# Four-layer sequence model: setup dissolved into the first layer, and softmax attention with its split parts and contractions placed anew

### What does this kernel compute?

```python
# L0: linear attention, 8 heads (softmax of q over channels, of k over time)
# L1, L3: mamba blocks (state size 16, inner width 512); L3 on permuted tokens
# L2: softmax attention, 16 heads of 16 channels:
xn = layer_norm(x, norm_w, norm_b)
q = (xn @ q_w + q_b).reshape(Bx, Tx, H, -1)
k = (xn @ k_w + k_b).reshape(Bx, Tx, H, -1)
att = jnp.einsum('bnhl,bmhl->bnmh', q, k)
att = att + (1.0 - mask) * -1000000.0
att = jax.nn.softmax(att, axis=2)
v = ((xn @ v_w + v_b) * src_mask[:, :, None]).reshape(Bx, Tx, H, -1)
y = jnp.einsum('bnmh,bmhl->bnhl', att, v).reshape(Bx, Tx, Dx)
e = jax.nn.silu(emb) @ emb_w + emb_b            # emb: 8 x 512
scale, shift = jnp.split(e[:, None, :], 2, axis=2)
h = layer_norm(y, sb_norm_w, sb_norm_b) * (1.0 + scale) + shift
h = jax.nn.silu(h) @ out_w + out_b
return x + h
# every layer takes its own scale and shift from the same emb in this way;
# the two mamba layers take a gate from it as well
```

### What does the change do?

The setup block is gone. Its loads, splits and constants stand at the head of layer 0, after a first load of x. Scale and shift are now computed with the 8 rows of silu(emb) as the stationary operand and 512 columns of weights moving (cond_project), copied by ScalarE and turned by 8-column transposes: for layer 0 ahead of the first projection, for layers 1 and 2 in the first batch, for layer 3 and the gates in the last batch. In the softmax layer the second and third part of q, k and of the maxima are formed by GpSimd, the copy of the products (products_out) goes from VectorE to ScalarE, and each contraction stands by itself between two steps (s counts the 64 steps) where two or more stood together. Norms are cut in halves, and x is loaded three batches ahead where it was two.

```diff
                     sp.sem_clear(s)
 
 
-def setup_block(nc, io, keep, early):
-
...
-def linear_attention(nc, io, keep, early):
+def linear_attention(nc, io, keep):
...
+        COND_BANK = {"L0": ps_v[0:B, 0, :], "L1": ps_k[0:B, 0, :], "L2": ps_k[0:B, 1, :], "L3": ps_k[0:B, 0, :]}
+        GATE_BANK = ps_k[0:B, 1, :]
+
+        def turned_bank(name):
+
+            if name == "L0":
+                return ps_v[:, 1, 0:2 * DH * B]
+            i = ("L1", "L2", "L3").index(name)
+            return ps_q[:, 0, i * 2 * DH * B:(i + 1) * 2 * DH * B]
...
+                sp.dma_start(rows[:], io["rows"][:, 0:4 * D].rearrange("o (r d) -> (o r) d", d=D)).then_inc(rows_in, 16)
+                sp.dma_start(x_in[:, 0, :, :], io["x"][0:T, :].rearrange("(k p) d -> p k d", p=P)).then_inc(x_ld[0], 16)
+                sp.dma_start(vecs[:], io["vecs"]).then_inc(vecs_in, 16)
+                sp.dma_start(cond_t[:], io["cond_t"]).then_inc(cond_in, 16)
+                sp.dma_start(mask_rest[:], io["mask_k"]).then_inc(mask_in, 16)
                 sp.dma_start(w[:], io["L0_w"]).then_inc(w_in, 16)
                 sp.dma_start(mask_t[:], io["mask_t"]).then_inc(w_in, 16)
-                with sp.Fori(0, B // 2) as pair:
+
+                def cond_load(name):
+                    c, n = COND_AT[name], (2 if name in ("L0", "L2") else 3) * D
+                    sp.dma_start(cond_w[:, :, c:c + n], io["cond_w"][:, :, c:c + n]).then_inc(cond_w_in[name], 16)
+
+                cond_load("L0")
+                sp.wait_ge(split, 4)
+                for a in range(3):
+                    sp.dma_start(row_stack[a:a + 1, :].rearrange("o (r d) -> o r d", d=D), row_parts[:, a, :]).then_inc(row_in, 16)
+                sp.wait_ge(ones_in, 3)
+                for a in range(3):
+                    sp.dma_start(k_left[a:a + 1, :], row_parts[1:2, a, :]).then_inc(k_in, 16)
+                sp.dma_start(x_in[:, 1, :, :], io["x"][T:2 * T, :].rearrange("(k p) d -> p k d", p=P)).then_inc(x_ld[1], 16)
+                sp.wait_ge(mask_split, 5)
+                sp.dma_start(io["mask_parts"], mask_parts[:]).then_inc(mask_st, 16)
+                cond_load("L1")
+                sp.wait_ge(mask_st, 16)
+                sp.dma_start(k_right[3:6, :, :], io["mask_parts"].rearrange("b a t -> a b t")).then_inc(k_in, 16)
+                cond_load("L2")
+                cond_load("L3")
+                sp.dma_start(gate_b[:], io["rows"][:, 6 * D:8 * D]).then_inc(gate_b_in, 16)
+                with sp.Fori(0, B // 2 - 1) as pair:
                     for p in range(2):
-                        b = pair * 2 + p
+                        b = pair * 2 + 2 + p
 
                         sp.wait_ge(res_ok, b + 1)
                         sp.dma_start(x_in[:, p, :, :], io["x"][bass.ds(b * T, T), :].rearrange("(k p) d -> p k d", p=P)).then_inc(x_ld[p], 16)
+                sp.wait_ge(cond_out, 5)
+                sp.dma_start(io["gates"].rearrange("l b d -> b l d"), gates[:]).then_inc(gates_st, 16)
...
+                    if not has_prev:
+                        dve.wait_ge(cond_tr, 1)
+                        dve.wait_ge(vecs_in, 16)
+                        coefs(Chain(dve, steps_a, 2, 0), "L0")
...
                 layer_norm(0, 0, 16)
+                mask_splits()
+                dve.wait_ge(heads_ok, 2)
...
+                dve.wait_ge(cond_tr, 2)
+                chain = Chain(dve, steps_b, 6, 0)
+                for name in ("L1", "L2", "L3"):
+                    coefs(chain, name)
+                chain.end()
...
+                def cond_row(name, n):
+
+                    act.wait_ge(cond_mm, n)
+                    act.activation(cond_rows[:, STYLE.index(name), :], COND_BANK[name], ACT.Copy).then_inc(cond_out, 1)
...
+                    if not has_prev:
+                        cond_row("L1", 2)
+                        cond_row("L2", 3)
+                        act.wait_ge(coef_ok, 1)
+                    if not has_next:
+                        cond_row("L3", 4)
+                        act.wait_ge(cond_mm, 5)
+                        act.activation(gates[:].rearrange("b l d -> b (l d)"), GATE_BANK, ACT.Copy).then_inc(cond_out, 1)
 
...
+                def cond_project(name):
+                    c = COND_AT[name]
+                    pe.wait_ge(cond_w_in[name], 16)
+                    for k in range(KE):
+                        last = pe.matmul(COND_BANK[name], silu_c[:, k, :], cond_w[:, k, c:c + 2 * D], start=(k == 0), stop=(k == KE - 1))
+                    last.then_inc(cond_mm, 1)
+
+                def gate_project():
+                    pe.wait_ge(gate_b_in, 16)
+                    for l, name in enumerate(("L1", "L3")):
+                        c = COND_AT[name] + 2 * D
+                        out = GATE_BANK[:, l * D:(l + 1) * D]
+                        for k in range(KE):
+                            pe.matmul(out, silu_c[:, k, :], cond_w[:, k, c:c + D], start=(k == 0), stop=False, skip_group_check=True)
+                        last = pe.matmul(out, one_b[:], gate_b[:, l * D:(l + 1) * D], start=False, stop=True, skip_group_check=True)
+                    last.then_inc(cond_mm, 1)
+
+                def cond_turn(name):
+
+                    for part in range(2 * DH):
+                        first = part if name in ("L0", "L2") else (part + DH) % (2 * DH)
+                        last = pe.transpose(turned_bank(name)[:, part * B:(part + 1) * B],
+                                            cond_rows[:, STYLE.index(name), first * P:(first + 1) * P], ident[0:B, 0:B])
+                    return last
 
...
+                    if not has_prev:
+                        pe.wait_ge(silu_done, 1)
+                        cond_project("L0")
+                        pe.wait_ge(w_in, 32)
+                        pe.wait_ge(ones_in, 1)
+                        pe.wait_ge(row_in, 48)
                     pe.wait_ge(xnT_ok, b + 1)
                     project(ps_q, xnT, wq, bias_pair("L0_bq")).then_inc(q_mm, 1)
+                    if not has_prev:
+                        pe.wait_ge(cond_out, 1)
+                        cond_turn("L0").then_inc(cond_tr, 1)
+                        pe.wait_ge(k_in, 64)
...
+                    if not has_prev:
+                        cond_project("L1")
+                        cond_project("L2")
+                    if not has_next:
+                        pe.wait_ge(filled, 4)
+                        cond_project("L3")
+                        gate_project()
...
+        rows, row_rest = probs[0:1, 0, 0, 2, :], probs[0:1, 0, 0, 3, :]
...
-                    if has_after:
-                        load_x(b + 2)
                     if has_post:
                         res_load(b - 1)
                     max_out(b, p, 1)
                     if has_next:
                         stack(b + 1, 1 - p)
                     max_out(b, p, 2)
+                    if has_after and not (isinstance(b, int) and b == B - 3):
+                        load_x(b + 3)
                     if has_post:
                         out(b - 1)
...
+                def rest_parts(b, i, g):
+                    n = b * 2 * DH + i * DH + g + 1
+                    pool.wait_ge(rest_ok, n)
+                    pool.sem_inc(passed_p, 1)
+                    pool.tensor_copy(parts[:, i, 1, g, :], rest[:, g, :]).then_inc(p2_ok, 1)
+                    pool.wait_ge(p2_ok, n)
+                    pool.sem_inc(passed_p, 1)
+                    pool.tensor_tensor(parts[:, i, 2, g, :], rest[:, g, :], parts[:, i, 1, g, :], ALU.subtract).then_inc(p3_ok, 1)
+
+                def max_rest(b, g):
+                    n = b * GROUPS + g + 1
+                    pool.wait_ge(mr_ok, n)
+                    pool.sem_inc(passed_p, 1)
+                    pool.tensor_copy(m_parts[:, g, 1, :], m_rest[:]).then_inc(m2p_ok, 1)
+                    pool.wait_ge(m2p_ok, n)
+                    pool.sem_inc(passed_p, 1)
+                    pool.tensor_tensor(m_parts[:, g, 2, :], m_rest[:], m_parts[:, g, 1, :], ALU.subtract).then_inc(m3_ok, 1)
+
+                @batches
+                def run(b, p, has_post, has_next, has_after):
+                    max_rest(b, 1)
+                    max_rest(b, 2)
+                    if has_after:
+                        rest_parts(b + 2, 0, 0)
+                    max_rest(b, 3)
+                    if has_after:
+                        rest_parts(b + 2, 0, 1)
+                    if has_next:
+                        max_rest(b + 1, 0)
+                    if has_after:
+                        rest_parts(b + 2, 1, 0)
+                        rest_parts(b + 2, 1, 1)
...
-                    if not (first(b) and i + g == 0):
-                        dve.wait_ge(p3_ok, n - 1)
-                    dve.scalar_tensor_tensor(rest[:], halves[g][:], bias, parts[:, i, 0, g, :], ALU.add, ALU.subtract).then_inc(rest_ok, 1)
-                    dve.wait_ge(rest_ok, n)
```

(204 more changed lines are left out.)

286 lines of the change are left out of this document (107 added, 179 removed).

### What does the profiler show before the change?

One profiled execution on the slowest core, in us unless ns is written; L12 is line 12 of the kernel. 1 busy time (PEld: TensorE's weight loads), 2 busy tenths in 40 slices (PEclk: granted clock), 3 DMA queues, 4 the chain that ended last, 5 costly groups with the idle time before them and its releaser, 6 DMA issues. The chain is left out here.

```text
span 3220.6 us, 43794 instructions
## 1 busy us (share of the span) xinstructions
PE 2539.0 (79%) x14356; PEld 1716.7 (53%) x14356; DVE 2266.4 (70%) x2983; ACT 2189.4 (68%) x3604; POOL 1709.5 (53%) x1285
## 2 busy tenths in 40 slices
PE   5878578888888889738888888947778778877885
PEld 4555356666767667612333333324566666656674
DVE  2444368887888887567777777626788788888783
ACT  0333389989988989614555555537988888878993
POOL 0000078888888889630000000016888888888895
PEclk8989799999999999968888999878999999999997
DMA  2000111111111111143444444011112111111111
GB/s 95 27 26 26 50 56 39 47 62 43 54 55 45 50 49 55 35 103 51 81 80 74 80 80 74 14 57 47 49 35 72 43 62 55 54 56 67 44 65 48
DMA packets 104230, 177.09 MB, mean 55 GB/s; under 512 B 10741, under 2 KB 91421, under 8 KB 95166
## 3 DMA queue, kind: packets, MB, share of 16 engines
q1 hardware_dynamic: 99775, 161.69, 19.1%
q0 software_dynamic: 4224, 12.59, 1.2%
HBM read 139.70 MB, written 34.14 MB: 54 GB/s over the span
## 5 line engine op out<-in xcount | busy, mean ns | idle before, releaser
L1027 POOL TENSOR_TENSOR l_h<-l_h,l_c_all 128x512 f32<-128x512 f32 x1024 | 1381.1, 1367 | 269.4 <-DVE l_h L949 252.8
L949 DVE TENSOR_TENSOR_SCAN l_h<-l_dA,l_ps_dbu 128x512 f32<-128x512 f32 x1024 | 1213.4, 1209 | 342.3 <-ACT l_dA L839 172.6
L1202 PE MATMUL l_ps_dbu<-ident,l_dub 128*128 128x128 f32 x4096 | 653.2, 284 | 227.1 <-ACT l_dub L825 149.8
L825 ACT ACTIVATE l_dub<-l_duT,l_b_tok 128x512 f32<-128x512 f32 x1024 | 727.3, 715 | 84.7 <-PE l_ps_dbu L1202 77.4
L839 ACT ACTIVATE l_dA<-l_dt,l_a_neg 128x512 f32<-128x512 f32 x1024 | 728.2, 715 | 0.2
L1177 PE MATMUL l_ps_y<-ident,l_h 128*128 128x128 f32 x4096 | 645.0, 282 | 25.2 <-POOL l_h L1027 18.6
L1202 PEld LDWEIGHTS l_ps_dbu<-ident,l_dub 128*128 128x128 f32 x4096 | 488.5, 145 | 285.9 <-DVE l_h L949 148.8
L1177 PEld LDWEIGHTS l_ps_y<-ident,l_h 128*128 128x128 f32 x4096 | 503.6, 146 | 167.1 <-issue 95.1
L1639 ACT ACTIVATE l_probs<-l_ring 128x512 f32<-128x512 f32 x512 | 284.9, 598 | 310.4 <-PE l_ring L1763 307.5
L1472 DVE TENSOR_REDUCE l_q_max<-l_ring 128x1 f32<-128x512 f32 x512 | 327.8, 682 | 150.9 <-PE l_ring L1756 146.2
L980 POOL DMA_INDIRECT l_x_in<-x_dram,l_idx_x x32 | 36.3, 1135 | 746.1 <-DMA l_idx<-in_idx 739.7
(11 more groups left out here) (236 smaller groups left out, 3081.0 us busy)
## 6 DMA issues: line engine op xcount, KB each, us to landing
l_c_all<-c_rows_dram SPq DMA_DIRECT2D x64, 1024.0 KB, 4.7
l_res<-x_dram SPq DMA_DIRECT2D x24, 512.0 KB, 5.6
parts_dram<-l_parts SPq DMA_DIRECT2D x48, 256.0 KB, 2.7
l_qs<-parts_dram SPq DMA_DIRECT2D x48, 256.0 KB
l_ks<-parts_dram SPq DMA_DIRECT2D x48, 256.0 KB
l_x_in<-x_dram SPq DMA_DIRECT2D x16, 512.0 KB, 5.0
x_dram<-l_res SPq DMA_DIRECT2D x16, 512.0 KB, 3.0
su_cond_w<-in_cond_w SPq DMA_DIRECT2D x1, 5120.0 KB, 15.1
```

What stands on the lines that cost most here:

```text
L825: return act.activation(dub[:, n % 2, t, :], duT[:, p, t, :], ACT.Copy, scale=b_tok[:, p, t, n:n + 1])
L949: dve.tensor_tensor_scan(h[:, h_slot(s), :], dA[:, s % DA_RING, :], ps_dbu[:, dbu_slot(s), :], 0.0, ALU.mult, ALU.add).then_inc(scan_ok, 1)
L1027: pool.tensor_tensor(h[:, h_slot(s), :], h[:, h_slot(s), :], c_all[:, (n // C_GROUP) % 2, n % C_GROUP, :], ALU.mult).then_inc(hc_ok, 1)
L1202: last = pe.transpose(ps_dbu[:, dbu_slot(s), t * P:(t + 1) * P], dub[:, n % 2, t, j * P:(j + 1) * P], ident[:])
```

### How fast was the old version?

| | |
|---|---|
| time, median of 3 runs | 3218.99 us (3209.97 to 3224.61) |
| the profiled execution | 3222.26 us, span 3220.6 us, granted TensorE clock 0.904 |
| busy share of the span | TensorE 79%, VectorE 70%, ScalarE 68%, GpSimd 53% |
| matmuls of the setup block | first at 17.6 us |
| first transpose of layer 0 | 69.0 us |
| softmax layer | 1370 us to about 2070 us |

### What was predicted before the run?

The start was taken as a serial chain; in the softmax layer no engine is full, and TensorE and VectorE take turns holding things up. 3219 - 35 (start) - 35 (softmax layer) = 3149 us, range 3105 to 3195.

### Faster or slower?

Run time went down by 2.4%.

The changed kernel takes 3142.62 us, median of 4 runs (3138.7 to 3148.34), beside 3221.8 us for the kernel before. The ratio is 0.976, with a 95% interval of 0.973 to 0.979: about 77 us less by the ratio, 79 us by the medians. The profiled execution spans 3140.0 us at a granted TensorE clock of 0.91.

What follows compares the result with a forecast made beforehand.

Steps and rivals of the forecast that it cites:

- The start: Setup and layer 0: a serial chain; first projection 50 to 55 us earlier, 15 to 20 us back, net 35 us less.
- The term: Layer 0: style projections of about 7 us each, partly hidden behind ScalarE waits, put 15 to 20 us back on the path.
- The softmax layer: Softmax layer: some 9 us per batch taken from VectorE and TensorE's work spread more evenly give 35 us less.
- The earlier load of x: Softmax layer: earlier loads of x bring nothing, since no large wait hangs on them.
- The size of the room: Softmax layer: of 11.5 us per batch with TensorE idle, 4 to 5 go, times 8 batches: 35 us less.
- The clock: Softmax layer: TensorE's granted clock read as 0.90 per batch of 86 us; no gain from it was counted.
- The way to slower: Softmax layer: GpSimd's 64 moved operations stop VectorE for 89 us, giving 3273 us; thought unlikely, slower overall 0.05.

### Why was the prediction right in its sum, and wrong in one step?

The kernel went from 3221.8 to 3142.6 us for two reasons: layer 1 starts 41 us earlier, because setup no longer stands ahead of layer 0, and the softmax layer is about 39 us shorter, because TensorE waits less for the two engines that read its score banks and works less at its lower clock. The prediction was right in the time (3149 us forecast) and near in both of its halves (35 us each), but one of its steps was wrong, its sum for the softmax layer left out the clock, and the size of one half rested on a number that doesn't bear it.

- **The start, main cause one.** The forecast was that layer 0 reaches its first projection 50 to 55 us earlier and that 15 to 20 us come back. The first projection went from 72.5 us to 18.3 us, 54.2 us earlier. Layer 1 starts 41.1 us earlier, so 13 us came back. The term was a little too large. It counted the conditioning projection of layer 0 (5.6 us), which stands ahead of the first projection and is thus already in the 54.2 us, and those behind it ran at 3.5 to 3.6 us each, the fast figure of the estimate. The conditioning matmuls and turns behind the first projection take some 15 us of TensorE in all; which of them delayed the layer was not shown. With only the start changed the kernel took 3179 us.
- **The softmax layer, main cause two.** The forecast was 35 us less, from the relief of VectorE and the even spread of TensorE's blocks. It was 39 us by the traces, 37 us by the medians and 29 us by the ratios to the kernel before. Both causes are real: with VectorE keeping its work but all places changed the kernel took 3162 us, with the old places but the work moved it took 3170 us, with both 3143 us and with neither 3179 us. TensorE's waits for the two readers of the score banks fell from 53 us (35.0 for VectorE, 18.0 for ScalarE) to 10 us. The relief may be worth more than the 3170 us show, because x was loaded two batches ahead in that kernel and VectorE then waited 15 us for it.
- **The earlier load of x: the step that failed.** The prediction said that loading x three batches ahead brings nothing, since no large wait hung on these loads. That was true of the kernel before (0.4 us in the steady part), where the norm began after the tenth step of a batch. The change also moved the norm to the second and third step. With x loaded two ahead and everything else changed the kernel took 3180 us: VectorE stood 3 to 8 us in each of five batches, the maxima behind it waited, and the whole 37 us of the softmax part were gone. Even with the norm at its old place the relief alone brought four such waits, 15 us together. The step looked at the waits of the old order, and should have asked what the new order needs.
- **The size of the room.** The prediction took 4 to 5 us per batch from 11.5 us of idle TensorE in one stretch of 86 us; the stretches of 86 us on either side have 9.0 and 9.5 us. The five middle batches went from 85.3 to 78.7 us, 6.6 us each or 33 us together, and the first and the last two less, 40 us in all. The number of batches (8 full ones) was too high and the gain of each too low, and the two errors cancelled, which is luck. Of the 33 us only 7 lay in idle time (TensorE idle 47.4 us before, 40.0 us after). The other 26 us lay in time that the profile shows as busy (379.2 and 353.5 us), with the same matmuls.
- **The clock, which the sum for the softmax layer left out.** The prediction took the granted clock of 0.90 there as given. In these five batches TensorE fell to its lower clock 14 times before and 6 times after, and worked 74.4 us there before and 45.9 us after. Score matmuls that follow one another directly start every 0.42 us at the lower clock and every 0.22 us at the full one, so that is about (74.4 - 45.9) / 2 = 14 us of the 33 (an estimate from one execution of each; no run held the clock fixed). It is also why a score matmul for the exponentials has 410 ns on average before and 399 ns after: those at the full clock take 383 ns in both, and 59 and 35 of the 512 are slow ones. With the contractions at the new places and VectorE keeping its work the falls were down to 6 as well. About 11 us of the busy time, 2.3 us per batch, are left beside the clock. The Trainium skill, Perfetto Trace Analysis, section "Identifying the Most-Contended Engine", says that matmul occupancy is a poor measure of how near TensorE is to its limit, because matmuls are pipelined. This trace agrees, by these 11 us: no matmul was taken away.
- **The way to slower did not come.** The fear was that GpSimd's work holds VectorE up. GpSimd needs 0.61 us for a cast and 1.16 us for a subtraction, and the row maximum of VectorE, which reads PSUM, kept its 0.68 us.
- **Where further gain went.** A new wait of 49 us in the layer, once in every batch, is for three small transfers of row maxima that land 14 us after their issue, behind 3.1 MB of stacked operands at about 126 GB/s. The lower clock comes with it: five of the six falls begin in this wait and outlast it by 5 to 12 us. The wait was not in the prediction. But it is mostly not worth its 49 us: with that traffic cut to about half, by leaving out most of the loads of k, the wait fell to 10 us and the kernel to only 3132 us, since ScalarE's Silu block with its two table loads, hidden under it until then, was waited for instead (28 us), and the clock fell six times in the middle batches as before that edit.

### What carries over to other kernels?

When an operation is moved to an earlier place, what feeds it has to move as well: a prefetch distance that looks useless by the waits of the old order can be what the new order rests on (here 37 us). Judge the room of TensorE by the length of a step or a batch and by its granted clock there, not by its idle time alone: here a batch shrank by 6.6 us while its idle time fell by 1.5 us. Short waits for a reader can cost more than their own length, because the clock can fall behind them. And before a large wait is priced, look at what else stands still under it, because it is only worth the part that nothing else covers (here 8 to 10 us of 40).

### What did the runs show of the hardware?

TensorE's clock fell in a layer in which TensorE is 89% busy. In the five middle batches before, 14 falls to the lower clock of 3.4 to 13.7 us each began 1 to 4 us after TensorE had begun to stand for only 1.8 to 3.1 us. With each contraction by itself between two steps there were 6, with VectorE's work moved away (393.5 us) or left in place (409.5 us).

Small transfers suffer from large ones that were issued earlier, and a queue of another engine hardly saves them: 14.0 us to land in SyncE's queue, 12.4 us in GpSimd's, and 1.7 us at other times of the batch. With the loads of k cut, so that about half of the traffic was left, the same transfers landed 2.1 to 3.1 us after their issue in six of seven batches.

At the start of the softmax layer VectorE stands still under GpSimd's filling of constants, in the kernel after as before (timeline of after):

```profile
1329.77 13.75 POOL L1452 MEMSET l_qs<- 6x16384 bf16 x1
...
1335.95 23.62 DVE L1521 TENSOR_SCALAR l_x_in<-l_x_in,l_moments,l_rstd 128x256 f32<-128x256 f32 x4 [0.60 <-ACT l_rstd L1688]
...
1357.41 2.02 POOL L1457 MEMSET l_v<- 128x1024 f32 x2
```

Four operations that take 0.4 us each elsewhere in the layer end only when the second long fill and the short ones behind it are done, and take 23.62 us. The GpSimd casts and subtractions that the change brought into the steady part did no such thing to the maxima. VectorE's norm operations, which read and write SBUF, took 396 and 395 ns on average before (those on x and on y) and 403 and 405 ns after, at most 10 ns more.
